# Expert weight conversions in quarter rows, spread over three stages of a transformer layer

### Which function is being tuned?

```python
x = x + attn(layernorm(x))      # 32 query heads of 64, 8 key/value heads, softmax, plus a memory read-out
h = layernorm(x)
topk_w, topk_idx = top_k(softmax(h @ router_w.T), 2)   # weights normalised over the two
moe = sum over e of combine[:, e] * (silu(h @ gate_w[e]) * (h @ up_w[e]) @ down_w[e])      # 8 experts, inner width 1408
shared = silu(h @ s_gate_w + s_gate_b) * (h @ s_up_w + s_up_b) @ s_down_w + s_down_b       # inner width 2816
return x + moe + shared
```

### Which lines change?

- A conversion's piece is given to the DMA as 512 rows of 1,408 elements, not as 128 rows of 5,632. The bytes are the same.
- Of the 96 conversions, 69 are issued in the pairs (one each, two in every eighth pair up to pair 55, none in pairs 58 and 60), 19 beside the shared gate and up, and 8 in the shared down product, one under way at a time.
- The first two chunks of `sgu` are issued in pairs 58 and 60, not after pair 63's conversion.
- The loads of the third and fourth `sdn` chunk are issued ahead of the first two gathered pieces, and behind four conversions each.
- TensorE's transposes of the normalised rows in the pairs are made in two steps of four, not in three of two and three.

```diff
@@ convert (GpSimd)
-                g.dma_start(ew_b[P * u:P * (u + 1), :], ew_d[P * u:P * (u + 1), :]).then_inc(s_cv[u % 4], 16)
+                g.dma_start(ew_b[P * u:P * (u + 1), :].rearrange("p (a w) -> (p a) w", a=4),
+                            ew_d[P * u:P * (u + 1), :].rearrange("p (a w) -> (p a) w", a=4)
+                            ).then_inc(s_cv[u % 4], 16)
@@ the pairs and the shared chunks (GpSimd)
         for G in range(NB * NP):
             g.wait_ge(s_sc, NP * G + 1)
-            convert(done, G + 1, 1)
-            done = G + 1
-
-        g.wait_ge(s_x2[2], 64)
-        load_sgu(0)
-        load_sgu(1)
+            if G in (NB * NP - 6, NB * NP - 4):
+                g.wait_ge(s_x2[2], 64)
+                load_sgu(0 if G == NB * NP - 6 else 1)
+                continue
+            units = 2 if G < NB * NP - 8 and G % 8 == 7 else 1
+            convert(done, done + units, 1)
+            done += units
+        in_pairs = done
+        assert in_pairs + 27 == UNITS
         for c in range(2, SC):
             load_sgu(c)
-            convert(done, 64 + 8 * (c - 1) // 5, 2)
-            done = 64 + 8 * (c - 1) // 5
+            convert(done, in_pairs + 19 * (c - 1) // 20, 2)
+            done = in_pairs + 19 * (c - 1) // 20
...
-        assert done == UNITS
         g.wait_ge(s_o, 4)
         g.dma_start(sdn1[:, :], sdn_d[1]).then_inc(s_sdn[1], 16)
+        convert(done, done + 4, 1)
+        done += 4
+        g.wait_ge(s_d, NT)
+        g.dma_start(sdn0[:, :], sdn_d[2]).then_inc(s_sdn[0], 16)
+        convert(done, done + 4, 1)
+        assert done + 4 == UNITS
+        g.wait_ge(s_d, 2 * NT)
+        g.dma_start(sdn1[:, :], sdn_d[3]).then_inc(s_sdn[1], 16)
...
         load_piece(0, 0)
         load_piece(0, 1)
-        g.wait_ge(s_d, NT)
-        g.dma_start(sdn0[:, :], sdn_d[2]).then_inc(s_sdn[0], 16)
-        g.wait_ge(s_d, 2 * NT)
-        g.dma_start(sdn1[:, :], sdn_d[3]).then_inc(s_sdn[1], 16)
@@ the pairs (TensorE)
-                elif b >= 1 and 1 <= n <= 8 and 12 <= tc < 15:
+                elif b >= 1 and 1 <= n <= 8 and 13 <= tc < 15:
...
-                    if tc == 12:
+                    if tc == 13:
...
-                    ins = transposes(NT + T, h, psJ, (0, 2, 5)[tc - 12], (2, 5, 8)[tc - 12])
+                    ins = transposes(NT + T, h, psJ, 4 * (tc - 13), 4 * (tc - 12))
```

### What did one profiled run look like?

How to read it: one execution, slowest core, us unless ns; L and a number is a source line. 1 busy time by engine, 2 the same in 40 slices (tenths; PEclk the granted TensorE clock), 3 DMA queues, 4 the chain that set the end, 5 groups by cost and what they waited for, 6 DMA issues and landing times.

```text
span 3478.3 us, 65764 instructions; the slowest of 8 cores (3427.6 to 3478.3 us)
## 1 busy us (share of the span) xinstructions
PE 3252.8 (94%) x24977; PEld 1730.4 (50%) x25259; DVE 931.0 (27%) x2146; ACT 1254.2 (36%) x1528; POOL 672.3 (19%) x732
## 2 busy tenths in 40 slices
PE   4979998999898888999999999989999999999998
PEld 2434444444454444444444444456666666666664
DVE  5323334434434424211011122211111111111111
ACT  2248898989899992110001000001111111111110
POOL 0000000000000000021100000034444444444442
PEclk9999999999999999999999999999999999999999
DMA  8877788997988756899999665455576483774823
GB/s 207 148 139 140 147 158 143 166 156 139 156 156 141 129 93 143 116 122 130 120 124 125 120 189 142 139 185 136 162 250 187 122 254 78 233 196 108 250 49 59
DMA packets 130717, 517.91 MB, mean 149 GB/s; under 512 B 64624, under 2 KB 65136, under 8 KB 96880
## 3 DMA queue, kind: packets, MB, share of 16 engines
q0 software_dynamic: 92544, 386.18, 59.6%
q1 hardware_dynamic: 37872, 127.52, 12.7%
HBM read 1152.52 MB, written 230.24 MB: 398 GB/s over the span
## 4 chain that ended last, share of the span: by engine, by line
PE 82%; DMA 8%; ACT 4%; issue 4%; DVE 2%; another core or an unknown queue 0%; SPq 0%; ACTq 0%; POOLq 0%; DVEq 0%; POOL 0%
PE psS L905 21%; PE psS L805 17%; PE psV L885 10%; PE psS L695 8%; PE psV L712 8%; PE psV L849 7%; PE psQ L676 5%; ACT pb L989 4%; DMA xb<-x 2%; DMA x2s<-x_r 2%; DMA sgu_sb<-sgu 2%; DMA wqr<-wq_b 2%; PE psJ L729 1%; PE psS L637 1%; DVE stat L1060 1%
## 5 line engine op out<-in xcount | busy, mean ns | idle before, releaser
L989 ACT ACTIVATE pb<-psS 128x1024 bf16<-128x1024 f32 x1024 | 985.7, 1033 | 84.8 <-PE psS L695 75.0
L805 PE MATMUL psS<-xlnT,sgu_sb 128*128 128x512 bf16 x2757 | 612.9, 382 | 24.0 <-DMA sgu_sb<-sgu 18.5
L1021 ACT ACTIVATE sl<-psS 128x352 bf16<-128x352 f32 x156 | 72.3, 463 | 1120.0 <-PE psS L905 1113.5
L695 PE MATMUL psS<-qT,kT 64*128 64x512 bf16 x2048 | 408.5, 391 | 51.4 <-ACT pb L989 24.8
L805 PEld LDWEIGHTS psS<-xlnT,sgu_sb 128*128 128x128 bf16 x2816 | 276.8, 98 | 357.9 <-issue 32.1
L712 PE MATMUL psV<-va,pb 128*128 128x65 bf16 x8192 | 437.6, 196 | 17.8 <-issue 15.8
L712 PEld LDWEIGHTS psV<-va,pb 128*128 128x128 bf16 x8192 | 317.0, 98 | 249.9 <-issue 240.2
L905 PE MATMUL psS<-wc,xgT 128*128 128x352 bf16 x1872 | 381.6, 314 | 6.5 <-DMA wc<-ew_b,widx 4.8
L905 PE MATMUL psS<-wd,xgT 128*128 128x352 bf16 x2496 | 378.9, 313 | 0.2 <-issue 0.2
L545 POOL DMA_INDIRECT wd<-ew_b,widx x273 | 272.0, 996 | 326.4 <-PE psS L905 218.0
L849 PE MATMUL psV<-sdn,hA 128*128 128x512 bf16 x1316 | 299.7, 381 | 11.1 <-DVE osb L1362 8.4
(11 more groups left out here) (146 smaller groups left out, 2466.6 us busy)
## 6 DMA issues: line engine op xcount, KB each, us to landing
ew_b<-ew POOLq DMA_DIRECT2D x96, 1408.0 KB, 17.4
xb<-x SPq DMA_DIRECT2D x32, 1024.0 KB, 12.8
wqr<-wq_b SPq DMA_DIRECT2D x64, 512.0 KB, 6.3
sgu_sb<-sgu POOLq DMA_DIRECT2D x22, 1024.0 KB, 20.6
x_r<-xb SPq DMA_DIRECT2D x16, 1024.0 KB, 10.1
x2s<-x_r SPq DMA_DIRECT2D x64, 256.0 KB, 3.9
out<-osb SPq DMA_DIRECT2D x64, 256.0 KB, 3.5
sdn<-sdn POOLq DMA_DIRECT2D x4, 2816.0 KB, 23.7
```

Source lines behind the costliest of these rows:

```text
L695: ins = t.matmul(psS[:, o:o + 512], kT[64 * hd:64 * hd + 64, S * (n % 4) + P * tc:S * (n % 4) + P * (tc + 1)], qT[64 * hd:64 * hd + 64, 51 ...
L805: ins = t.matmul(ps, sgu[:, o:o + P], xln((tb + 1) % 4, kc, 0, 512), start=(kc == 0), stop=(kc == KC - 1))
L989: own.mark(s.activation(pb[:, 1024 * (it % 3):1024 * (it % 3 + 1)], psS[:, 1024 * (it % 2):1024 * (it % 2 + 1)], AF.Exp, scale=SCALE), s_ex)
L1021: own.mark(s.activation(sl[:, CG * (n % 2):CG * (n % 2 + 1)], psS[:, 512 * (n % 2):512 * (n % 2) + CG], AF.Silu), s_dsil)
```

### How fast was the old version?

| | |
|---|---|
| time, median of 3 runs | 3474.2 us (3465.93 to 3563.19) |
| profiled execution, its own time | 3479.9 us |
| its span, slowest of 8 cores | 3478.3 us (the others from 3427.6) |
| TensorE matmul busy | 3252.8 us (94% of the span) |
| ScalarE busy | 1254.2 us (36%) |
| GpSimd's queue, share of 16 DMA engines' span | 59.6%, 386.18 MB |

### Did it help?

Slower: a run takes 2.2% more time than it did.

The changed kernel took 3547.96 us (median of 4 runs) beside 3470.06 us for the kernel before on the same chip: 1.0224 times as long, 95% interval 1.0188 to 1.0259, some 78 us. It is slower; that it is slower by more than 2% the interval leaves open. Runs in which the cores of one die had a lower granted clock are left out of every ratio; here that is one of the four (3802.48 us, 0.90 instead of 0.98), in the last experiment three of five.

A forecast was written before the change was run, and what follows sets the result against it. TensorE, busy for 94% of the span, was taken to set the end, sharing the path with ScalarE's exponentials in attention. 16 - 6 = 10 us gained, plus some 6 us from an undisturbed start, gave 3458 us, range 3430 to 3488 us.

The forecast's parts named there:

- the price of 4 us for these eight: Shared down product: eight conversions moved beside residual row loads and a 2.8 MB load were to cost 4 us.
- The prediction's own way to the other side: Down product and pairs: residual rows wait 22 us, query weights 32 us, less 16 us gained, ending at 3512 us.
- Doubled pairs: Pairs with two conversions: they run late and make query weights late, at a cost of 2 us.
- 16 us from the waits for gate and up weights: Shared gate and up: earlier first chunks and 13 fewer conversions were to gain 16 of 18.5 us of waits.
- 6 us from an undisturbed start: Start of the shared stage: being undisturbed was to gain some 6 us more.
- shorter rows let the small loads pass in between: Pairs: shorter conversion rows were to let small loads through, with 2 us left for late query weights.
- The transposes in two steps: Transposes of normalised rows in the pairs: the same work in other steps, so no change in time.

The follow-up runs named there:

- the last experiment: Changed kernel with neither doubled pairs nor conversions in the down product, 34 beside gate and up: 3508.0 and 3511.7 us, beside 3483.8 to 3500.6 us for the kernel before.

### Why was the prediction wrong?

It forecast a gain of some 16 us, to 3458 us, and the kernel lost 78 us.

The main cause is the eight conversions that were moved into the shared down product. The prediction put 4 us on them. With these eight alone put back beside gate and up, the kernel took 3490.6 us instead of 3548.0, and the down product 312.2 us instead of 369.7 (mean of the cores): they cost 57.5 us. The stage has little TensorE time to spare (305 of 315 us were busy before) and small loads with a short term: each load of residual rows has four tiles, some 19.6 us, to land. Before, such loads landed after 3.9 us at the median and overran that term by a few us, beside the 2.8 MB loads of down weights. Beside a conversion they now took 16.8 us at the median, beside a conversion and a down weight load together 31.0 us, on the slowest core's path 36.7 and 49.3 us, and what is over 19.6 us goes to the end. With the conversions kept apart from those loads the stage still took 343.7 us, so about 26 us came from the two side by side; how the other 33 us divide between a conversion and a load that follows right on it is not shown.

Both kinds of DMA come from different engines, the conversions from GpSimd and the row loads from SyncE. The Trainium skill, "DMA: Bandwidth & Descriptors", section "Issuing engines are not separate DMA queues", says that such DMAs run on the same 16 DMA engines and interleave; the traces here agree (7.0 us to landing at the median with the eight conversions, 3.8 us without).

The step that failed is the price of 4 us for these eight. It was put down without a sum, from the reading that TensorE waited for late residual rows only three times, 8.4 us in all, and so that the stage had room. The runs showed 57.5 us in its place. Few waits did not mean room, since a wait is only what stands over a term: the first 15.7 us of delay (19.6 - 3.9) cost nothing by this estimate, and what comes on top goes to the end. On the slowest core the four late loads on the path were 53.5 us over 19.6 us each, and TensorE waited 54.3 us. The prediction's own way to the other side named this mechanism, but priced it by the old mean wait, 8.4 / 3 = 2.8 us for each of the eight, 22 us in all, which was too little as well.

Doubled pairs were priced at 2 us, for late query weights. With one conversion in each pair, the eight still in the down product, the kernel took 3515.7 us; the pairs took 15.7 us less and gate and up 12.3 less (the same pairs differ by some 9 us from one execution to another). The waits for query weights in the pairs fell from 6.9 to 1.6 us, so that term alone was nearer 5 than 2 us. The row that the prediction took for it, with a longest wait of 8.1 us, lies ahead of the pairs, at 193 us, before the first conversion is issued at 219 us, and says nothing of doubled pairs. The prediction had the numbers for the larger part, a pair of 16.7 us and a conversion of 17.4, and said that a doubled pair runs late; it did not say that nothing makes that up. 69 conversions at 16.0 us are some 1104 us of work for 1098.7 us of pairs, and GpSimd ended them 10 to 45 us after the last score.

That also took most of the gain. The prediction counted 16 us from the waits for gate and up weights and 6 us from an undisturbed start. These waits did go, 15.5 us on the mean of the cores. But from the last score to the first down matmul only 2.9 us were gained (642.6 to 639.7 us), because TensorE now waited there for VectorE, 18.6 us where it was 4.2: the conversions left over from the pairs lie beside the stores of the last normalised rows, these took up to 28.5 us to land, not 4.7 to 7.9, and VectorE waits for their buffers (14.4 us in the cores' mean). With one conversion in each pair, where nothing is left over, 15.2 us were gained (627.4 us): the idea was right, and its size near.

That shorter rows let the small loads pass in between was wrong from the start: the conversions' queue shows 92,544 packets before and after, so there were no shorter rows for the DMA. With rows that are really apart the packets rose to 135,552, and the down product fell by 10 us only. The Trainium skill, "DMA: Bandwidth & Descriptors", section "Queues, rings and completion order", says that a DMA engine takes turns between its queues packet by packet; by that, short packets should let the row loads through. The trace agrees in small part for these loads (10 of the 59.5 us that the down product grew); the loads of down weights kept their packets.

The transposes in two steps were expected to change nothing. No run tried them alone; with single pairs, and these transposes and the early loads, the pairs took 1083.0 us beside 1084.8 before.

### What carries over to other kernels?

Before background DMA work is moved, add up its time to landing for each stage and hold it against the stage's length, and look up the shortest term of the other loads there (buffers times tile time): few waits in a stage do not mean that it has room. Here 96 conversions of 16.0 us are 1536 us of the 1721 us of the pairs and of gate and up before, and what was moved out of one stage was paid for in another. And look at the packet count to see whether a reshaped DMA is another DMA at all.

### What did the runs show of the hardware that was not expected?

The contiguous piece of a conversion, 1,408 KB, was cut into the same packets whether it was written as 128 or as 512 rows: 64 of 22 KB.

Short packets do not make a conversion faster or slower to matter (16.6 us to landing, 16.0 with long ones), but with a conversion in 512 of them the pairs took 1063.0 us, not 1098.7, less than the 1084.8 us of the kernel before. On core 0, between 220 and 1,270 us, the waits of TensorE that differ most are those put down to nothing that the profile shows ("issue"): 42.7 us before and 45.4 us after the change, with these the longest after it (total us, times, longest us):

```profile
PE psV L723 <- issue: 18.2, 16, 2.6
PE psJ L740 <- issue: 9.7, 4, 5.8
PE psS L706 <- issue: 8.8, 6, 3.0
```

and with short packets 10.4 us in all:

```profile
PE psV L723 <- issue: 7.9, 7, 2.4
...
PE psQ L687 <- issue: 1.3, 1, 1.3
```

The trace's DMA records show what they wait for. The profile has a DMA queue that it calls "instruction", with 213 packets of 16 KB. On all eight cores, every such wait of more than 1 us in the pairs ended 2.2 to 3.9 us after a packet of that queue started, 101 of 101 before and 103 of 103 after the change (40 of 41 with short packets), though only 17% to 18% of all moments lie so soon after one. So TensorE was, by all that the records show, waiting for instructions to be loaded. On core 0 a conversion's packet of 22 KB was under way for 2.6 us at the median, one of 2.75 KB for 0.23 us; that the instruction packets stood behind the long ones fits this, and is not shown packet by packet. As a mean of the cores these waits fell from 33.6 to 13.3 us in the pairs, which is 20.3 of the 35.7 us; shorter waits for query weights (6.9 to 3.1 us) and 12.5 us less of busy matmuls, at a mean granted clock of 0.99 instead of 0.98, make up the rest.
